# One maximum over two banks of scores in both attentions of a two-layer kernel

## The chip, the cores and the metric

The kernel runs on one core of a Trainium2 chip. The metric is the device time of one execution in microseconds (us). In the profile PE is TensorE (matmul), PEld its weight load, DVE is VectorE, ACT is ScalarE, POOL is GpSimd and SP is SyncE, which issues transfers.

## The reference, cut to what matters

Two layers follow each other on an input of 4 batches of 512 tokens with 128 channels, all in float32. Each layer is a cross-attention to a context of 154 rows and then a mixture of experts. Only the two softmaxes matter here.

```python
# layer 0: 16 heads of 64; the first 150 context rows, and the last 4 in a softmax of their own
s = jnp.einsum('bhid,bhjd->bhij', q, k) * SCALE
p = jax.nn.softmax(s, axis=-1)
o = jnp.einsum('bhij,bhjd->bhid', p, v)
# layer 1: 16 heads of 8; all 154 context rows
scores = jnp.einsum('bnhd,bmhd->bhnm', q, k) * scale
attn = jax.nn.softmax(scores, axis=-1)
out = jnp.einsum('bhnm,bmhd->bnhd', attn, v).reshape(B, N, IMAGE_DIM)
```

Every softmax row needs its maximum before its exponentials can be taken.

## The kernel before

One program holds attention 0, mixture 0, attention 1 and mixture 1, one after the other, with a hand-written instruction order on each engine and semaphores between them. Tokens lie on the 128 partitions: a batch of 512 tokens is 4 tiles `t`. The 16 heads form 4 groups `g` of 4. A batch has 16 slots `(g, i)`, and a slot has four sets of 128 x 150 (attention 0) or 128 x 154 (attention 1) scores. In attention 0 slot `i` is a pair of heads by two token tiles, one tile to a bank of PSUM; in attention 1 it is one head by four tiles, two to a bank. In both a slot fills two banks (its two halves), and successive slots use banks 0, 1 and 2, 3 in turn.

A slot passes through the engines like this. PE writes the scores (`score`, L1089 and L1898), and signals each half. DVE takes the maxima (`scan`, L789 and L1763), negated, into `neg_max`. ACT takes four exponentials (L673 and L1688), each with its row sums, two for a half; it waits for the half's maxima before the first of the two. DVE takes the reciprocals of the sums (`recip`), POOL multiplies the exponentials by them (`norm_head`), PE turns the result a group later (`turn_head`), DVE copies it out of PSUM (`turn_out`), and PE multiplies it with the values (`P` events in attention 0, `mix` in attention 1). PE may write a half again once ACT has finished that half of the slot two before.

Each engine does its queue strictly in order. DVE's body is `scan` of this slot, then `recip` of a slot before, then `turn_out` of a head of the group before, then the events of the previous slot (`use`). ACT's body takes the exponentials of a slot with other work in between: in attention 1 the events of the previous slot stand after the first two exponentials. Among these events are `Q0` to `Q3`, in which PE makes a query block of the next batch, ACT adds a bias out of PSUM into `q1` (L1637), and DVE forms the low part from both (L1739); `K0` and `K1` (keys, L1641 on ACT); `V`, `VR` (values); `W0` to `W3` and `W2` (output product with DVE's addition to `x_tok`); `XN` and `LT`, `GT` and their like (norm and routing). All events of attention 1 share one PSUM bank, so the next event's product waits until the one before was read. `mix_out` (L1670) is ACT's reading of the finished attention output.

Of the kernel before, what the change touches and what calls it, by code (L numbers as in the profile page):

```python
# [25 lines left out]
ALU = mybir.AluOpType  # L26
ACT = mybir.ActivationFunctionType
AX = mybir.AxisListType
# [13 lines left out]
CTX, IPA = 154, 4  # L42
ORG = CTX - IPA
# [117 lines left out]
def program(nc, a, out):  # L161
    stack = ExitStack()

    def sem(name):
        return stack.enter_context(nc.semaphore(name))

    def sb(where, name, shape, dtype=F32):
        return where.enter_context(nc.sbuf_tensor(name, shape, dtype))

    with stack:  # L170
# [27 lines left out]
        neg_max = [sb(stack, f"neg_max{n}", [P, GH, NT]) for n in range(2)]  # L198
# [110 lines left out]
        psum = stack.enter_context(nc.psum_tensor("psum", [P, 8, 512], F32))  # L309
        scores0 = [psum[:, t, 0:2 * ORG].rearrange("p (h j) -> p h j", h=2) for t in range(NT)]  # L310
        scores = [psum[:, 2 * n:2 * n + 2, :].rearrange("p a (h j) -> p (a h) j", h=2) for n in range(2)]
# [37 lines left out]
        scores_ready = sem("scores_ready")  # L349
        scores_scanned = sem("scores_scanned")  # L350
# [50 lines left out]
        scores1_ready = sem("scores1_ready")  # L401
        scores1_scanned = sem("scores1_scanned")
# [319 lines left out]
        def attention0_vector(dve):  # L722
# [65 lines left out]

            def scan(b, g, i):  # L789

                for half in range(2):
                    pair, t = slice(2 * (i // 2), 2 * (i // 2) + 2), 2 * (i % 2) + half
                    dve.wait_ge(scores_ready, 32 * b + (8 * g + 2 * i + half + 1))
                    nc.vector.tensor_reduce(neg_max[g % 2][:, pair, t], scores0[t], AX.X, ALU.max, negate=True)\  # L794
                        .then_inc(scores_scanned, 1)

            def image_shift(b, held, bank, use):

# [76 lines left out]
            def body(b, post, nxt):  # L875
# [5 lines left out]
                for g in range(GROUPS):  # L881
                    for i in range(GH):
                        begun = not (first and g == 0)
                        scan(b, g, i)
                        if i == 2:
                            recip(b, g, 0)
                        elif i == 0 and begun:
                            recip(b, g - 1, 1)

                        for args in turns:  # L890
                            turn_out(*args)
                        for event in waiting:
                            use(event, b, uses, before)
                        waiting = slots[g, i]
                        turns = [(b, g - 1, i)] * begun + [(b, g - 1, GH)] * (begun and i == GH - 1)
                        if first and GH * g + i <= 4:
                            prepare(GH * g + i)
                        if (g, i) == ((1, 3) if first else (1, 1)):
                            image_recip(b)
                        if nxt and (g, i) == (0, 2):  # L900
                            in_first(b + 1)
                        if nxt and (g, i) == (1, 0):
                            in_second(b + 1, var + 1)
                        if post and (g, i) == (3, 1):
                            out_second(b - 1, var + (2 if nxt else 1))
# [816 lines left out]
        def attention1_vector(dve):  # L1722
# [38 lines left out]
                                          work1.rearrange("p (t e) -> p t e", t=NT)[:, :, 0:E1]).then_inc(work1_free, 1)  # L1761

            def scan(b, g, i):  # L1763
                for half in range(2):
                    t = slice(2 * half, 2 * half + 2)
                    dve.wait_ge(scores1_ready, 32 * b + (8 * g + 2 * i + half + 1))
                    nc.vector.tensor_reduce(neg_max[g % 2][:, i, t], scores[i % 2][:, t, 0:CTX], AX.X, ALU.max, negate=True)\  # L1767
                        .then_inc(scores1_scanned, 1)

            def recip(b, g, i):  # L1770
                dve.wait_ge(probs1_ready, 32 * b + (8 * g + 2 * i + 2))
# [12 lines left out]
            def body(b, post, nxt):  # L1784
                begins = isinstance(b, int) and b == 0
                slots, uses, before = layer1_slots(post, nxt), USES1[post, nxt], uses1_before(b)
                vec.begin(base[0] if begins else base[0] + (b - 1) * LN_MARKS)
                waiting, turns = [], []
                for g in range(GROUPS):
                    for i in range(GH):  # L1790
                        begun = not (begins and g == 0)
                        scan(b, g, i)
                        if i:
                            recip(b, g, i - 1)
                        elif begun:
                            recip(b, g - 1, GH - 1)
                        for args in turns:
                            turn_out(*args)
                        for event in waiting:
                            use(event, b, uses, before)  # L1800
                        waiting = slots[g, i]
                        turns = [(b, g - 1, i)] * begun + [(b, g - 1, GH)] * (begun and i == GH - 1)
                        if post and (g, i) == (2, 1):
                            out_second(b - 1, b + 3 * BATCH)
                        if not post:
                            xa_ends[0]((g, i))
                for args in turns:
                    turn_out(*args)
                for event in waiting:
                    use(event, b, uses, before)  # L1810
# [717 lines left out]
```

## Time and profile before

| what | value |
|---|---|
| median of 3 runs (lowest to highest) | 868.33 us (867.69 to 868.69) |
| the profiled execution, its own time | 867.03 us |
| its span in the profile | 865.2 us |
| busy: PE, DVE, ACT, POOL | 778.0, 599.3, 537.3, 454.2 us |

Attention 0 lies at about 25 to 270 us of the span, attention 1 at about 450 to 641 us; between and behind them are the mixtures. A busy share is an average over these stages. The granted clock of TensorE is given as a share of its full 2.4 GHz. "Idle before" a group of instructions is the time in which its engine did nothing, and the name behind it is what ended that time.

### The profile page before, as it was taken

Reading aid. Unit: us, or ns where it says so; the run is one execution under the profiler, and the core shown is the slowest. Engines: PE = TensorE matmul, PEld = TensorE weight load, DVE = VectorE, ACT = ScalarE, POOL = GpSimd, SP = SyncE. Lnnn points to the kernel's source line nnn. Section 1 sums busy time; section 2 is a strip of 40 time slices with the busy share of each in tenths; the row PEclk is TensorE's granted clock in tenths of the full one; section 3 lists DMA queues with packets and bytes.
Section 4 is the critical chain, followed back from the end, with each engine's and each line's share of the span. In section 5 each row is a group of like instructions: output and inputs, shape, how many; then the busy total and the mean of one; then the engine's idle time right before and its main releaser. Section 6 shows DMA issues by size and latency. Waiting matters only on the chain.

```text
span 865.2 us, 14024 instructions
## 1 busy us (share of the span) xinstructions
PE 778.0 (90%) x4169; PEld 579.0 (67%) x4169; DVE 599.3 (69%) x1444; ACT 537.3 (62%) x1656; POOL 454.2 (53%) x556
## 2 busy tenths in 40 slices
PE   8899998998998988999988787887877999999997
PEld 7776675676665766777766565565645777668785
DVE  2567757767573875777856777677747996788785
ACT  1357646645652664555557675757647787768785
POOL 0345453543443874766677675655535444465464
PEclk8879999999999999999995998989899999899999
DMA  9400000300000333323510000000000002222120
GB/s 221 177 1 2 1 1 1 100 1 1 4 1 1 100 98 113 122 97 119 210 60 0 1 2 0 1 0 1 1 1 1 0 1 76 67 67 75 58 76 26
DMA packets 18781, 40.75 MB, mean 47 GB/s; under 512 B 2656, under 2 KB 9056, under 8 KB 18336
## 3 DMA queue, kind: packets, MB, share of 16 engines
q1 hardware_dynamic: 16688, 36.81, 13.2%
q10 hardware_dynamic: 2032, 3.20, 1.5%
q8 instruction: 29, 0.48, 0.2%
q14 instruction: 32, 0.26, 0.1%
HBM read 38.76 MB, written 1.25 MB: 46 GB/s over the span
## 4 chain that ended last, share of the span: by engine, by line
PE 50%; DVE 15%; POOL 13%; issue 12%; ACT 7%; DMA 1%; POOLq 0%; SPq 0%; DVEq 0%; ACTq 0%
POOL h_lo L1401 6%; PE psum L496 6%; PE psum L498 5%; PE psum L497 5%; PE psum L1036 4%; PE psum L1073 3%; PE psum L2105 3%; POOL probs L1562 3%; PE psum L2107 3%; PE psum L2106 3%; PE psum L1052 2%; PE psum L1126 2%; PE psum L1044 2%; ACT probs L1688 2%; PE psum L1925 1%
## 5 line engine op out<-in xcount | busy, mean ns | idle before, releaser
L1688 ACT ACTIVATE probs<-psum,neg_max 128x154 f32<-128x154 f32 x256 | 97.0, 405 | 42.2 <-DVE neg_max L1767 42.1
L1401 POOL TENSOR_TENSOR h_lo<-h,h_hi 128x512 fp32r<-128x512 f32 x68 | 87.8, 1292 | 49.8 <-ACT h_hi L1344 49.6
L673 ACT ACTIVATE probs<-psum,neg_max 128x150 f32<-128x150 f32 x256 | 95.0, 393 | 25.0 <-DVE neg_max L794 25.0
L2245 POOL TENSOR_TENSOR h_lo<-h,h_hi 128x512 fp32r<-128x512 f32 x40 | 54.1, 1352 | 58.1 <-ACT h_hi L2194 57.9
L546 POOL TENSOR_TENSOR rests<-probs,rden 128x88 f32<-128x88 f32 x64 | 21.5, 335 | 100.1 <-DVE rden L822 99.9
L2342 DVE TENSOR_TENSOR h<-psum,shares 128x512 f32<-128x512 f32 x80 | 53.9, 685 | 20.1 <-ACT psum L2184 19.0
L1562 POOL TENSOR_TENSOR probs<-probs,rden 128x512 f32<-128x512 f32 x64 | 66.7, 1042 | 0.0
L548 POOL TENSOR_TENSOR probs<-probs,rden 128x512 f32<-128x512 f32 x64 | 66.7, 1042 | 0.0
L828 DVE COPY probs_t<-psum 128x512 f32<-128x512 f32 x64 | 43.4, 677 | 29.8 <-PE psum L1126 29.8
L1366 ACT ACTIVATE psum<-psum 128x512 f32<-128x512 f32 x64 | 37.2, 582 | 41.5 <-PE psum L498 41.0
L1469 DVE TENSOR_TENSOR gated<-psum,shares 128x512 f32<-128x512 f32 x64 | 44.0, 688 | 24.0 <-ACT psum L1366 23.8
L1767 DVE TENSOR_REDUCE neg_max<-psum 128x2 f32<-128x308 f32 x128 | 54.9, 471 | 7.1 <-PE psum L1912 6.7
L794 DVE TENSOR_REDUCE neg_max<-psum 128x2 f32<-128x300 f32 x128 | 54.4, 463 | 7.7 <-PE psum L498 6.4
L2184 ACT ACTIVATE psum<-psum,b_cols 128x512 f32<-128x512 f32 x80 | 52.5, 658 | 11.5 <-PE psum L498 10.3
L1561 POOL TENSOR_TENSOR rests<-probs,rden 128x104 f32<-128x104 f32 x64 | 23.1, 362 | 69.3 <-DVE rden L1772 68.9
L496 PE MATMUL psum<-xt_bhi,w_both 128*128 (+1 forms) x136 | 56.3, 414 | 3.2 <-DVE h L1474 1.8
L1912 PE MATMUL psum<-keys,q 128*128 128x154 f32 (+1 forms) x256 | 51.3, 323 | 8.2 <-ACT probs L1688 6.2
L1344 ACT ACTIVATE h_hi<-h 128x512 fp32r<-128x512 f32 x68 | 42.6, 626 | 25.9 <-DVE h L1474 22.6
L2194 ACT ACTIVATE h_hi<-h 128x512 fp32r<-128x512 f32 x80 | 49.9, 625 | 11.3 <-DVE h L2342 10.9
L2105 PE MATMUL psum<-h_hi,w2s_hi 128*128 128x512 f32 x128 | 54.1, 423 | 3.0 <-POOL h_lo L2245 2.0
L1688 ACT ACTIVATION_READ_ACCUMULATOR probs<-psum,neg_max 128x1 f32 x256 | 56.6, 221 | 0.0
L1778 DVE COPY probs_t<-psum 128x512 f32<-128x512 f32 x64 | 43.0, 676 | 19.2 <-PE psum L1925 18.9
(262 smaller groups left out, 2341.4 us busy)
## 6 DMA issues: line engine op xcount, KB each, us to landing
shares<-share_dram SPq DMA_DIRECT2D x32, 512.0 KB, 3.7
shares<-share_dram SPq DMA_DIRECT2D x20, 256.0 KB, 3.4
raw<-in_w SPq DMA_DIRECT2D x2, 2048.0 KB, 11.2
raw<-in_w SPq DMA_DIRECT2D x1, 3264.0 KB, 13.0
share_first<-share_dram SPq DMA_DIRECT2D x8, 256.0 KB, 3.4
x_tok<-in_x SPq DMA_DIRECT2D x4, 256.0 KB, 14.7
act<-share_dram SPq DMA_DIRECT2D x4, 256.0 KB, 3.6
out<-x_tok SPq DMA_DIRECT2D x4, 256.0 KB, 3.1
```

The lines of the kernel that those rows point to most:

```text
L496: nc.tensor.matmul(dst, w[0], x[0], start=True, stop=False)
L548: nc.gpsimd.tensor_tensor(rows[:, :, 0:MAIN], rows[:, :, 0:MAIN], r.to_broadcast([P, NT, MAIN]), ALU.mult)\
L673: last = nc.scalar.activation(probs[g % 2][:, head, t, :], scores0[t][:, h, :], ACT.Exp, bias=neg_max[g % 2][:, head, t:t + 1], accum_out= ...
L794: nc.vector.tensor_reduce(neg_max[g % 2][:, pair, t], scores0[t], AX.X, ALU.max, negate=True)\
L1401: nc.gpsimd.tensor_tensor(h0_lo[e % SPLITS][:], h0[e % 2][:], h0_hi[e % SPLITS][:].bitcast(F32), ALU.subtract)\
L1562: nc.gpsimd.tensor_tensor(rows[:, :, 0:MAIN], rows[:, :, 0:MAIN], r.to_broadcast([P, NT, MAIN]), ALU.mult)\
L1688: last = nc.scalar.activation(probs1[g % 2][:, i, t, :], scores[i % 2][:, t, 0:CTX], ACT.Exp, bias=neg_max[g % 2][:, i, t:t + 1], accum_ou ...
L1767: nc.vector.tensor_reduce(neg_max[g % 2][:, i, t], scores[i % 2][:, t, 0:CTX], AX.X, ALU.max, negate=True)\
L2105: nc.tensor.matmul(dst, w[0], h, start=start, stop=False)
L2184: nc.scalar.activation(dst, up1[u % 4], ACT.Gelu_apprx_tanh, bias=b1_cols[:, u:u + 1]).then_inc(gelu_done, 1)
L2245: engine.tensor_tensor(h1_lo[u % 4][:], src[u % 4][:], h1_hi[u % 4][:].bitcast(F32), ALU.subtract)\
L2342: nc.vector.tensor_tensor(h1[u % 4][:], act1_held[u % 2], shares1[:, e % RING1, :], ALU.mult).then_inc(h1_done, 1)
```

## The change

In both attentions `scan` waits until both halves of the slot are written, takes all four sets of maxima in one instruction over the two banks, and raises the semaphore by two. The counts that ACT and PE wait for stay as they are, so ACT's wait for the first half is now ended by the same instruction as that for the second.

```diff
             def scan(b, g, i):
 
-                for half in range(2):
-                    pair, t = slice(2 * (i // 2), 2 * (i // 2) + 2), 2 * (i % 2) + half
-                    dve.wait_ge(scores_ready, 32 * b + (8 * g + 2 * i + half + 1))
-                    nc.vector.tensor_reduce(neg_max[g % 2][:, pair, t], scores0[t], AX.X, ALU.max, negate=True)\
-                        .then_inc(scores_scanned, 1)
+                pair, t = slice(2 * (i // 2), 2 * (i // 2) + 2), 2 * (i % 2)
+                dve.wait_ge(scores_ready, 32 * b + (8 * g + 2 * i + 2))
+                nc.vector.tensor_reduce(neg_max[g % 2][:, pair, t:t + 2].rearrange("p h t -> p t h"),
+                                        psum[:, t:t + 2, 0:2 * ORG].rearrange("p t (h j) -> p t h j", h=2), AX.X, ALU.max,
+                                        negate=True).then_inc(scores_scanned, 2)
...
             def scan(b, g, i):
-                for half in range(2):
-                    t = slice(2 * half, 2 * half + 2)
-                    dve.wait_ge(scores1_ready, 32 * b + (8 * g + 2 * i + half + 1))
-                    nc.vector.tensor_reduce(neg_max[g % 2][:, i, t], scores[i % 2][:, t, 0:CTX], AX.X, ALU.max, negate=True)\
-                        .then_inc(scores1_scanned, 1)
+                dve.wait_ge(scores1_ready, 32 * b + (8 * g + 2 * i + 2))
+                nc.vector.tensor_reduce(neg_max[g % 2][:, i, :], scores[i % 2][:, :, 0:CTX], AX.X, ALU.max, negate=True)\
+                    .then_inc(scores1_scanned, 2)
```

Only DVE's queue changes. Two places of it follow. The first is attention 1, the last group of a batch, in the loop over batches 1 and 2 (a `REGISTER_ALU` there makes the value that the next instruction waits for). Before:

```order
L1766 REGISTER_ALU
L1767 TENSOR_REDUCE neg_max<-psum 128x2
L1766 REGISTER_ALU
L1767 TENSOR_REDUCE neg_max<-psum 128x2
L1772 RECIPROCAL rden<-den 128x4
L1776 REGISTER_ALU
L1778 COPY probs_t<-psum 128x512
L1738 REGISTER_ALU
L1739 SCALAR_TENSOR_TENSOR q<-psum,cols,q 64x512
```

And the same slot now, as the changed kernel has it:

```order
L1764 REGISTER_ALU
L1765 TENSOR_REDUCE neg_max<-psum 128x4
L1770 RECIPROCAL rden<-den 128x4
L1774 REGISTER_ALU
L1776 COPY probs_t<-psum 128x512
L1738 REGISTER_ALU
L1739 SCALAR_TENSOR_TENSOR q<-psum,cols,q 64x512
```

One reduction with four results stands where two with two each stood; what follows it is in the order of before. The second place is attention 0 on DVE, from the end of the routing of one batch into the first slots of the next. Before:

```order
L786 SCALAR_TENSOR_TENSOR route<-route,norm 128x64
L794 TENSOR_REDUCE neg_max<-psum 128x2 x2
L822 RECIPROCAL rden<-den 128x8
L794 TENSOR_REDUCE neg_max<-psum 128x2 x2
L828 COPY probs_t<-psum 128x512
```

And now:

```order
L786 SCALAR_TENSOR_TENSOR route<-route,norm 128x64
L793 TENSOR_REDUCE neg_max<-psum 128x2x2
L822 RECIPROCAL rden<-den 128x8
L793 TENSOR_REDUCE neg_max<-psum 128x2x2
L828 COPY probs_t<-psum 128x512
```

Nothing else moved; 64 slots of each attention lose one instruction each.

## Rows read from the trace of the kernel before

**Rows 1.** Stretches of the span: length, busy of PE, PEld, DVE, ACT, POOL, clock, DMA.
```profile
100.00:160.00 60.00, 55.51 (x391) 40.22 (x393) 42.98 (x130) 35.16 (x153) 27.39 (x52) 1.00 0.04 10
545.00:600.00 55.00, 44.61 (x282) 31.95 (x285) 41.44 (x107) 38.40 (x175) 34.14 (x47) 0.94 0.00 0
```
**Rows 2.** Maxima of attention 1 (L1767): durations min/median/max ns; DVE's wait; who waited.
```profile
L1767 DVE TENSOR_REDUCE neg_max<-psum x128: 447/469/568, 451.6 to 630.1; 128x2 f32<-128x308 f32 x128
...
  PE psum L1912: 6.7, 6
...
  ACT probs L1688: 42.1, 30
```
**Rows 3.** The same view for the maxima of attention 0 (L794).
```profile
L794 DVE TENSOR_REDUCE neg_max<-psum x128: 408/463/473, 25.8 to 255.9; 128x2 f32<-128x300 f32 x128
...
  PE psum L498: 6.4, 8
...
  ACT probs L673: 25.0, 17
```
**Rows 4.** The same view for two other operations of DVE out of PSUM.
```profile
L802 DVE TENSOR_REDUCE img_max<-psum x4: 415/420/425, 49.0 to 214.1; 128x64 f32<-128x256 f32 x4
...
L828 DVE COPY probs_t<-psum x64: 639/681/693, 46.5 to 265.7; 128x512 f32<-128x512 f32 x64
```
**Rows 5.** Timeline, attention 1, last group: start, length us, engine, operation, count, [wait].
```profile
582.74 0.86 DVE L1767 TENSOR_REDUCE neg_max<-psum 128x2 f32<-128x308 f32 x2
...
583.25 0.39 ACT L1688 ACTIVATE probs<-psum,neg_max 128x154 f32<-128x154 f32 x1 [0.59 <-DVE neg_max L1767]
...
584.00 0.69 ACT L1637 ACTIVATE q<-psum,cols 128x512 fp32r<-128x512 f32 x1
...
584.72 0.76 DVE L1739 SCALAR_TENSOR_TENSOR q<-psum,cols,q 64x512 fp32r<-64x512 f32 x1 [0.33 <-ACT q L1637]
...
585.50 0.86 DVE L1767 TENSOR_REDUCE neg_max<-psum 128x2 f32<-128x308 f32 x2
```
**Rows 6.** Timeline, attention 1, third group, where the norm of the last batch falls.
```profile
566.90 0.86 DVE L1767 TENSOR_REDUCE neg_max<-psum 128x2 f32<-128x308 f32 x2
...
569.24 1.00 POOL L528 TENSOR_TENSOR rstd_out<-rstd_out,minus_half 128x4 f32<-128x4 f32 x1
...
571.31 0.86 DVE L1767 TENSOR_REDUCE neg_max<-psum 128x2 f32<-128x308 f32 x2
...
571.82 0.39 ACT L1688 ACTIVATE probs<-psum,neg_max 128x154 f32<-128x154 f32 x1 [2.82 <-DVE neg_max L1767]
...
572.81 1.37 PE L1912 MATMUL psum<-keys,q 128*128 x4 [0.17 <-ACT probs L1688]
```
**Rows 7.** Timeline, attention 1, first group, where the next batch's keys are made.
```profile
547.29 0.39 ACT L1688 ACTIVATE probs<-psum,neg_max 128x154 f32<-128x154 f32 x1 [0.59 <-DVE neg_max L1767]
...
548.04 0.67 ACT L1641 ACTIVATE kf<-psum,cols 128x154 f32<-128x154 f32 x2
...
551.52 0.18 DVE L1772 RECIPROCAL rden<-den 128x4 f32<-128x4 f32 x1 [0.48 <-ACT probs L1688]
```
**Rows 8.** Timeline, attention 0, first slot of a batch.
```profile
143.53 0.39 ACT L673 ACTIVATE probs<-psum,neg_max 128x150 f32<-128x150 f32 x1 [3.99 <-DVE neg_max L794]
...
144.52 0.38 PE L496 MATMUL psum<-k_st,xt_cur 128*128 128x300 f32 x1 [1.98 <-ACT probs L673]
```
**Rows 9.** Chain that ended last, attention 0: start, length us, what.
```profile
91.63 0.73 DVE neg_max L794 x2
...
255.57 0.76 DVE neg_max L794 x2
```
**Rows 10.** Stretches in attention 1, columns as in rows 1.
```profile
568.00:571.50 3.50, 1.61 (x11) 0.99 (x9) 1.64 (x6) 1.00 (x6) 2.24 (x3) 0.93 0.00 0
571.50:577.50 6.00, 5.80 (x22) 4.82 (x23) 5.47 (x15) 5.16 (x25) 3.81 (x6) 0.50 0.00 0
582.50:588.50 6.00, 4.08 (x24) 3.06 (x25) 5.19 (x12) 4.50 (x20) 2.72 (x4) 1.00 0.00 0
```

## The prediction, made before the changed kernel ran

> **What bounds the kernel now.** I read the stretches first. In attention 0 PE is the bound: it is busy for 55.51 of 60 us, DVE for 42.98, ACT for 35.16 [rows 1]. In attention 1 no engine is: PE 44.61 of 55 us, DVE 41.44, ACT 38.40 [rows 1]. Such a stage is set by a chain that runs from engine to engine, so the question is not how much work DVE is spared but which end of a slot's maxima somebody waits for: the end of the first half, which lets ACT start, or the end of both, which lets DVE go on. Next I read who waits for the maxima. ACT did so 30 times, 42.1 us in all, in attention 1 [rows 2] and 17 times, 25.0 us, in attention 0 [rows 3]. Last I followed those waits in the timeline, to see what hangs on ACT afterwards.
>
> **What the new instruction costs.** A half took 463 ns for 300 elements and 469 for 308 [rows 2, 3]. What an element more costs is read from other rows: 256 elements took 420 [rows 4], so 43/44 = 0.98 ns; a copy of 512 took 681 [rows 4], so (681-463)/212 = 1.03 ns. The merged instruction is therefore about 463 + 300 x 1.03 = 772 ns in attention 0 and 469 + 308 x 1.03 = 786 in attention 1; with 0.98 it is 757 and 771. The other bound is that two banks are read like two whole instructions, 2 x 469 = 938. I take the per-element value, since 64 sets of 4 and two sets of 150 give nearly the slope of the plain copy, so grouping seems to cost nothing.
>
> Two numbers follow. The first exponential of a slot can start later by 786 - 469 = 0.32 or 772 - 463 = 0.31 us; I use **0.31** for both (bounds 0.29 and 0.47). DVE is free earlier: the pair took 0.86 us from the first start to the second end [rows 5, 6], so 0.86 - 0.79 = **0.07** (bounds 0.09 gained and 0.08 lost). The pair is shorter than 2 x 0.469 because the second half starts about 0.08 before the first ends. The Trainium skill, "VectorE: DVE Perf Modes", section "The DRAIN you can't avoid", says that the next DVE operation does not start until the pipe of the one before is empty; the 0.86 us speak against it here. By that rule a merge would spare 0.94 - 0.79 = 0.15 us of DVE instead of 0.07, and the sum below would be 1.5 us lower.
>
> **Where the 0.31 us lands, attention 1.** Three patterns repeat, and I counted them slot by slot.
> - Query slots. DVE's maxima start at 582.74, ACT starts its exponentials at 583.25 after 0.59 us of waiting, and after the first two of them comes ACT's bias of the query block at 584.00; DVE waits for that, starts its part at 584.72, and the next maxima at 585.50 follow it at once [rows 5]. So the loop of 585.50 - 582.74 = 2.76 us goes through the first half of the maxima alone; the second half has ended long before DVE's part. All of 0.31 is exposed: two slots in each of the three batches that prepare a next one, 6 places.
> - Key slots. ACT waited 0.59 us, and then runs its exponentials and key activations without a gap from 547.29 until DVE, which waited for them 0.48 us, takes the reciprocal at 551.52 [rows 7]; PE's value product and ACT's next reading hang on that. 3 places.
> - Norm slots. ACT waited 2.82 us until 571.82, and PE's next scores at 572.81 waited for those exponentials by 0.17 us [rows 6]. 3 places.
> - The very first slot of the stage starts in the same way. 1 place.
>
> That is 13 of the 30 waits: 13 x 0.31 = +4.0 us. Behind the other 17, PE or DVE is later than ACT anyway, and the delay lies under their work.
>
> **Where the 0.07 us lands, attention 1.** At 566.90 the maxima stand ahead of the reciprocal which POOL needs before it can do the norm at 569.24, and DVE's norm and the next maxima at 571.31 wait for that [rows 6]. Here the end of both halves counts. This and the first slot of a batch do so in three batches each, and the last two slots of the stage: 8 places, 8 x 0.07 = -0.6 us.
>
> **Attention 0.** The exponentials at 143.53 waited 3.99 us for the maxima, and PE's scores at 144.52 waited 1.98 us for those exponentials [rows 8]: 0.31 exposed. One more batch has the same, so 2 x 0.31 = +0.6. In the chain that ended last the maxima stand 11 times as DVE's own work in a row of DVE's work, the first at 91.63 and the last at 255.57 [rows 9]: 11 x 0.07 = -0.8.
>
> **What is costed at nothing.** In 14 slots DVE waited for PE's scores (6 and 8 times, 6.7 and 6.4 us) [rows 2, 3]. There it now waits for the second half too. In attention 0 that hides under PE, which has 4.5 us idle in 60 [rows 1]; in attention 1 ACT is still busy with the slot before. Should the cover be gone, each costs at most a half's length, 0.47 us, and is one of the reasons for the upper end. What is queued on DVE behind the longer wait are the reciprocal and the copies, for which POOL and PE wait. The waits dropped with the second instruction cost no busy time that the profile shows.
>
> **The sum.** 4.0 - 0.6 + 0.6 - 0.8 = +3.3 us (rounded from 4.03 - 0.56 + 0.62 - 0.77). The profiled execution took 867.03 us, 1.8 of it outside its span of 865.2, and would take 870.3. It lies 1.3 below the median of the runs, 868.33, against which I predict **871.6**. With the bounds of the instruction the sum is 15 x 0.29 - 19 x 0.09 = +2.6 to 15 x 0.47 + 19 x 0.08 = +8.6.
>
> **The rivals.**
> - DVE is the bound, and the kernel gets faster. Place: the slots in which DVE works without a gap. ACT does not wait in 128 - 47 = 81 of the 128 slots (30 + 17 waits) [rows 2, 3]. If the end of both halves counted in all of these and ACT's delays lay under DVE's work, 81 x 0.07 = 5.7 us would be gained: 862.6. With the 15 delays still exposed the sign turns when the end of both halves counts in more than 15 x 0.31 / 0.07 = 66 slots. I find 19, and DVE idles 13.6 of 55 us in attention 1 [rows 1]. The Trainium skill, "VectorE: DVE Perf Modes", section "Rules for kernel authors", asks for the smallest count of DVE operations; this rival is that rule.
> - The delay is absorbed. ACT starts 0.31 late, but something behind it was later still: PE's scores in the norm slots waited by only 0.17, which shows little cover, but a wait further on may take it up. If the 7 places outside the query slots and both of attention 0 go, 6 x 0.31 - 1.3 = +0.5 is left: 868.9.
> - TensorE's clock falls. Before 571.5 PE was busy for 1.61 of 3.50 us, and then the granted clock stood at 0.50, the lower level of 1.2 GHz, for 6 us; in the query slots PE is busy for 4.08 of 6.00 us at 1.00, the full 2.4 GHz [rows 10]. With the change these slots take 6.6 us for the same work. If the clock fell there, the 4.08 us would double, 2.5 us of idle time would take up a part, and about 1.6 us would be added in each of three batches: 871.6 + 4.7 = 876.3. The activity stays nearer to the stretch that kept its clock.
> - The merged instruction costs as much as two whole ones. Then the upper end of the sum holds, 868.33 + 8.6 = 876.9.
>
> **How the numbers follow.** About 0.2%, 1.7 us, is what a measurement of this kernel can tell from no change, so slower begins at 870.1. My forecast (the 0.31 exposed at most of 15 places, 870.0 to 873.2) has a chance of 0.60, of which 0.57 above 870.1; the absorbed delay 0.15; DVE as the bound 0.08; the clock 0.10; two whole instructions 0.07. Slower: 0.57 + 0.10 + 0.07 = 0.74. Within 0.2%: 0.03 + 0.15 = 0.18. Faster: 0.08. The range takes in the forecast, the absorbed delay and the dearer instruction, and leaves out the gain and a good part of the clock: 868.2 to 876.9.
>
> **What would show it right or wrong.** The merged instructions' row: 64 of each attention at 0.77 and 0.79 us (0.94: the last rival). ACT's idle time before its exponentials, ended by the maxima: up from 42.1 us in attention 1 by 13 x 0.31 or more. The loop of the query slots: 2.76 us now, 3.07 then; unchanged, the main step is wrong. The clock in the stretch of the query slots: 1.00 still. Attention 1 longer by 3 to 4 us, attention 0 by less than 1 either way. If the time falls, or if attention 0 changes more than attention 1, the reading of the chain was wrong.

## The result and the profile after

| | before | changed | ratio (95% interval) |
|---|---|---|---|
| median of 20 runs each | 865.02 us | 871.10 us | 1.0056 (1.0036 to 1.0076) |
| the same pair later, 23 and 12 runs | 866.29 us | 870.53 us | 1.0056 (1.0034 to 1.0078) |
| profiled execution, its span | 867.03, 865.2 us | 872.55, 870.6 us | |

The change costs 0.56%, which of 868.33 us is +4.9 us (3.1 to 6.6). The forecast was +3.3, a ratio of 1.0038, near the lower end of what was measured. DVE has less work and the kernel is slower. The page of the changed kernel shows both: engine, busy time, share and instructions; then groups with busy time, mean ns, and idle time before them with what ended it.

```profile
PE 778.1 (89%) x4169; PEld 580.5 (67%) x4169; DVE 593.4 (68%) x1316; ACT 537.3 (62%) x1656; POOL 453.7 (52%) x556
...
L1688 ACT ACTIVATE probs<-psum,neg_max 128x154 f32<-128x154 f32 x256 | 96.8, 402 | 48.1 <-DVE neg_max L1765 47.8
L673 ACT ACTIVATE probs<-psum,neg_max 128x150 f32<-128x150 f32 x256 | 94.8, 391 | 32.0 <-DVE neg_max L793 32.0
```

DVE was busy for 599.3 us before; 128 instructions fewer spare 5.9. ACT's own work is the same, but its idle time ahead of the exponentials is longer: 47.8 us for 42.1 in attention 1, and 32.0 for 25.0 in attention 0. The maxima themselves, in the view that gives duration, the engine's own wait and who waited, answer [rows 2] for attention 1,

```profile
L1765 DVE TENSOR_REDUCE neg_max<-psum x64: 768/796/801, 451.6 to 634.4; 128x4 f32<-128x616 f32 x64
...
  PE psum L1910: 9.8, 9
...
  ACT probs L1688: 47.8, 31
```

and [rows 3] for attention 0:

```profile
L793 DVE TENSOR_REDUCE neg_max<-psum x64: 721/784/785, 27.0 to 256.7; 128x4 f32<-128x600 f32 x64
...
  PE psum L498: 18.1, 21
...
  ACT probs L673: 32.0, 17
```

The merged instruction takes 796 and 784 ns, where a half took 469 and 463. DVE's waits for PE's scores grew from 6.7 to 9.8 and from 6.4 to 18.1 us: it now waits for both halves. The longer waits of attention 0 turn out below to cost nothing, so the sums of a wait view are not yet a price.

The query loop of [rows 5] in the timeline of the changed kernel (start, length, engine, operation, wait):

```profile
586.74 0.80 DVE L1765 TENSOR_REDUCE neg_max<-psum 128x4 f32<-128x616 f32 x1
...
587.57 0.39 ACT L1688 ACTIVATE probs<-psum,neg_max 128x154 f32<-128x154 f32 x1 [0.91 <-DVE neg_max L1765]
...
588.31 0.69 ACT L1637 ACTIVATE q<-psum,cols 128x512 fp32r<-128x512 f32 x1
...
589.03 0.76 DVE L1739 SCALAR_TENSOR_TENSOR q<-psum,cols,q 64x512 fp32r<-64x512 f32 x1 [0.71 <-ACT q L1637]
...
589.82 0.80 DVE L1765 TENSOR_REDUCE neg_max<-psum 128x4 f32<-128x616 f32 x1
```

From maxima to maxima it is 589.82 - 586.74 = 3.08 us, where it was 2.76. ACT waits 0.91 for 0.59, and what DVE saved on the maxima comes back as a longer wait for ACT's bias, 0.71 for 0.33. The chain that ended last says it in one pair of lines; before,

```profile
585.51 0.48 DVE neg_max L1767
```

and now:

```profile
589.82 0.81 DVE neg_max L1765
```

On the chain lies not the work of a slot's maxima but the time until ACT hears of the first result. That time went from one half to both.

Norm slots, third group, answering [rows 6]:

```profile
570.81 0.80 DVE L1765 TENSOR_REDUCE neg_max<-psum 128x4 f32<-128x616 f32 x1
...
573.09 1.01 POOL L528 TENSOR_TENSOR rstd_out<-rstd_out,minus_half 128x4 f32<-128x4 f32 x1
...
575.15 0.80 DVE L1765 TENSOR_REDUCE neg_max<-psum 128x4 f32<-128x616 f32 x1
...
575.99 0.39 ACT L1688 ACTIVATE probs<-psum,neg_max 128x154 f32<-128x154 f32 x1 [2.76 <-DVE neg_max L1765]
...
576.97 0.50 PEld L1910 LDWEIGHTS psum<-keys,q 128*128 128x128 f32 x2 [0.89 <-issue]
576.98 0.71 PE L1910 MATMUL psum<-keys,q 128*128 x2 [0.49 <-ACT probs L1688]
```

From the first maxima to the norm on POOL it was 569.24 - 566.90 = 2.34 and is 2.28: here the end of both halves counts, and 0.06 is gained. From the second maxima to ACT's start it was 0.51 and is 0.84, and PE's wait for those exponentials grew from 0.17 to 0.49: 0.32 lost. The stretches of [rows 1] and [rows 10], moved along with the delay (length, busy time of PE, PEld, DVE, ACT, POOL, granted clock, DMA):

```profile
101.00:161.00 60.00, 55.22 (x387) 40.10 (x379) 41.63 (x114) 34.91 (x152) 27.35 (x52) 1.00 0.04 11
550.00:605.00 55.00, 44.33 (x273) 32.02 (x277) 40.17 (x86) 37.18 (x172) 33.61 (x46) 0.91 0.00 0
...
576.00:582.00 6.00, 5.51 (x26) 4.45 (x28) 5.15 (x11) 5.13 (x25) 4.07 (x6) 0.53 0.00 0
586.50:592.50 6.00, 3.87 (x22) 2.85 (x22) 4.45 (x9) 4.17 (x19) 2.71 (x4) 1.00 0.00 0
```

In the query slots the granted clock is still 1.00, its upper level. Over the stretch of attention 1 it is 0.91 for 0.94; more on that below.

### The profile page after: what moved, and what is told of

It reads as the page before. It is cut to its first block, busy times and chain, and to the rows that moved or that the text cites. A ratio compares the mean times of both kernels' runs of the same rounds, so it can differ in the third digit from the quotient of the medians.

```text
span 870.6 us, 13991 instructions
## 1 busy us (share of the span) xinstructions
PE 778.1 (89%) x4169; PEld 580.5 (67%) x4169; DVE 593.4 (68%) x1316; ACT 537.3 (62%) x1656; POOL 453.7 (52%) x556
## 4 chain that ended last, share of the span: by engine, by line
PE 49%; DVE 14%; POOL 13%; issue 13%; ACT 8%; DMA 1%; POOLq 0%; SPq 0%; DVEq 0%; ACTq 0%
POOL h_lo L1401 6%; PE psum L496 6%; PE psum L498 6%; PE psum L497 6%; PE psum L1036 3%; PE psum L1073 3%; PE psum L2103 3%; POOL probs L1562 3%; PE psum L2105 3%; PE psum L2104 3%; ACT probs L1688 3%; PE psum L1126 2%; PE psum L1052 2%; PE psum L1044 2%; DVE neg_max L1765 1%
## 5 line engine op out<-in xcount | busy, mean ns | idle before, releaser
L1688 ACT ACTIVATE probs<-psum,neg_max 128x154 f32<-128x154 f32 x256 | 96.8, 402 | 48.1 <-DVE neg_max L1765 47.8
L793 DVE TENSOR_REDUCE neg_max<-psum 128x4 f32<-128x600 f32 x64 | 49.7, 778 | 18.7 <-PE psum L498 18.1
L1765 DVE TENSOR_REDUCE neg_max<-psum 128x4 f32<-128x616 f32 x64 | 50.8, 794 | 10.7 <-PE psum L1910 9.8
L2192 ACT ACTIVATE h_hi<-h 128x512 fp32r<-128x512 f32 x80 | 49.9, 624 | 11.2 <-DVE h L2340 10.9
## 6 DMA issues: line engine op xcount, KB each, us to landing
raw<-in_w SPq DMA_DIRECT2D x2, 2048.0 KB, 11.2
```

What stands on the lines that cost most here:

```text
L1688: last = nc.scalar.activation(probs1[g % 2][:, i, t, :], scores[i % 2][:, t, 0:CTX], ACT.Exp, bias=neg_max[g % 2][:, i, t:t + 1], accum_ou ...
L1765: nc.vector.tensor_reduce(neg_max[g % 2][:, i, :], scores[i % 2][:, :, 0:CTX], AX.X, ALU.max, negate=True)\
```

## The experiments

Each us below is the ratio's distance from 1 times the median of the kernel before on the same chip in the same hour (864.81, 866.23 or 866.29 us).

**Attention 1 alone, and attention 0 alone.** Each takes one half of the change's diff; the other attention keeps its two instructions.

```diff
-                    dve.wait_ge(scores1_ready, 32 * b + (8 * g + 2 * i + half + 1))
-                    nc.vector.tensor_reduce(neg_max[g % 2][:, i, t], scores[i % 2][:, t, 0:CTX], AX.X, ALU.max, negate=True)\
-                        .then_inc(scores1_scanned, 1)
+                dve.wait_ge(scores1_ready, 32 * b + (8 * g + 2 * i + 2))
+                nc.vector.tensor_reduce(neg_max[g % 2][:, i, :], scores[i % 2][:, :, 0:CTX], AX.X, ALU.max, negate=True)\
+                    .then_inc(scores1_scanned, 2)
```

> The merged maxima in attention 1 alone; attention 0 keeps two instructions. Theory (the later end of the first half, 0.31 us, exposed at 13 places, against 8 x 0.07 gained): +3.4 us on the kernel before, nearly all of the changed kernel's difference of about +4.9; ACT's idle time before its exponentials in attention 1 up from 42.1 to about 47 us. Rival A (DVE is the bound, the first half's end doesn't matter): 8 to 64 x 0.07 less, -0.6 to -4.5 us. Rival B (the loss lies in attention 0 as much as in attention 1): about +2.5.

Measured: 869.81 us, ratio 1.0040 (1.0010 to 1.0071), +3.5 us (0.9 to 6.1).

```diff
-                    dve.wait_ge(scores_ready, 32 * b + (8 * g + 2 * i + half + 1))
-                    nc.vector.tensor_reduce(neg_max[g % 2][:, pair, t], scores0[t], AX.X, ALU.max, negate=True)\
-                        .then_inc(scores_scanned, 1)
+                dve.wait_ge(scores_ready, 32 * b + (8 * g + 2 * i + 2))
+                nc.vector.tensor_reduce(neg_max[g % 2][:, pair, t:t + 2].rearrange("p h t -> p t h"),
...
+                                        negate=True).then_inc(scores_scanned, 2)
```

> The merged maxima in attention 0 alone; attention 1 keeps two instructions. Theory: PE is busy for 55.5 of 60 us there, so little follows: 2 x 0.31 - 11 x 0.07 = -0.2 us by the prediction, +0.3 by the slot times of the changed kernel's trace; between -0.8 and +0.8 either way. Rival (the loss lies in attention 0 as much as in attention 1): about +2.5 us. Rival (DVE is the bound there): 64 x 0.07 = -4.5 us.

Measured: 863.55 us, ratio 0.9997 (0.9967 to 1.0027), -0.3 us (-2.9 to +2.3). The loss lies in attention 1. In attention 0, 64 instructions fewer bring nothing that can be measured, and ACT's longer waiting (31.8 us in this trace for 25.0) costs nothing that can be either.

**The late signal without the merge.** Two instructions stay, but the first half's result is told only with the second's. The same edit was made in attention 0.

```diff
-                    nc.vector.tensor_reduce(neg_max[g % 2][:, i, t], scores[i % 2][:, t, 0:CTX], AX.X, ALU.max, negate=True)\
-                        .then_inc(scores1_scanned, 1)
+                    last = nc.vector.tensor_reduce(neg_max[g % 2][:, i, t], scores[i % 2][:, t, 0:CTX], AX.X, ALU.max, negate=True)
+                last.then_inc(scores1_scanned, 2)
```

> Both attentions keep their two instructions of a half each, but both halves are signalled to ACT by the second one. DVE's work is that of the kernel before; only ACT's start is later, by the pair's 0.86 less the first half's 0.47 = 0.39 us in place of 0.31. Theory (the lost early signal is the whole cause): 15 x 0.39 = +5.9 us, and none of the gains of DVE's shorter work, so slower than the changed kernel by 1 to 2 us. Rival (the larger instruction itself is the cause: its length, its two banks, its wait for both halves): no change, 0 +- 1 us. Rival (the clock does most of it, by chance of phase): something in between, with the granted clock of the last groups below that of before.

Measured: 872.66 us, ratio 1.0095 (1.0064 to 1.0125), +8.2 us (5.5 to 10.8). It loses at least as much as the changed kernel (+4.9, 3.1 to 6.6) although no instruction was merged, so the loss needs neither the larger instruction nor its two banks: the lost early signal alone brings it. The expected 5.9 lies inside the interval; since 8.2 is well above it, the edit was run in attention 1 alone as well.

> Attention 1 alone keeps two instructions but signals both halves with the second one; attention 0 as before. The same edit in both attentions gave +8.2 us where 5.9 had been expected. Theory: 13 x 0.39 = +5.1 us. If attention 1 is where the surplus lies, +7 to +8; if attention 0 is, about +5 here and 3 there.

Measured: 874.25 us (6 runs), ratio 1.0103 (1.0078 to 1.0129), +8.9 us (6.8 to 11.2). The surplus over 5.1 is in attention 1, and its trace shows part of where it comes from. The loop of the query slots is as it should be: 588.23 - 585.09 = 3.14 us, 0.38 more than 2.76.

```profile
585.09 0.86 DVE L1767 TENSOR_REDUCE neg_max<-psum 128x2 f32<-128x308 f32 x2
...
585.99 0.39 ACT L1688 ACTIVATE probs<-psum,neg_max 128x154 f32<-128x154 f32 x1 [0.98 <-DVE neg_max L1767]
...
588.23 0.86 DVE L1767 TENSOR_REDUCE neg_max<-psum 128x2 f32<-128x308 f32 x2
```

But at two other places a single step of about 1.6 us stands in its slot times. At the first, in the first slots of the third batch, the stretches of this kernel,

```profile
541.50:545.00 3.50, 3.50 (x15) 1.70 (x15) 1.97 (x6) 2.33 (x12) 2.14 (x5) 0.50 0.00 0
```

and of the kernel before are:

```profile
541.00:544.50 3.50, 3.50 (x23) 2.04 (x24) 2.22 (x8) 2.34 (x12) 2.01 (x5) 1.00 0.00 0
```

PE is busy all the time in both, but at a granted clock of 0.50 it gets through 15 matmuls where it did 23. At the second place, near 600 us, the clock is again 0.50 for 1.00. Without these two steps (1.60 and 1.55) the exponentials of that execution fall behind by 7.85 - 3.15 = 4.7 us over attention 1, near the 5.1 of the theory; smaller steps of the clock the other way, up to 0.8, are still in it. This accounts for one execution. The mean granted clock of the six runs, 0.942 for 0.947 in the kernel before, agrees with such stretches in the others, but no trace of them shows it, and whether the late signal brings the stretches is open.

**Place against number.** In attention 1, sixteen merges in the four slots that the prediction named, and then the other 48 alone (the two branches exchanged):

```diff
+                if (g, i) in ((0, 2), (2, 2), (3, 2), (3, 3)):
+                    dve.wait_ge(scores1_ready, 32 * b + (8 * g + 2 * i + 2))
+                    nc.vector.tensor_reduce(neg_max[g % 2][:, i, :], scores[i % 2][:, :, 0:CTX], AX.X, ALU.max, negate=True)\
+                        .then_inc(scores1_scanned, 2)
+                else:
...
```

> Attention 1 alone, and merged only in the four slots of a batch that the prediction named: third slot of the first group (keys), third of the third group (norm), last two of the last group (queries); 16 merged instructions in place of 64, the other 48 slots keep two. Theory (place decides): 12 x 0.31 = +3.7 us, as much as all 64 of attention 1 or slightly more, since the gains elsewhere are missing. Rival (every merge costs alike, for example by its longer wait): 16/64 of what attention 1 alone costs, about +0.9 to +1.2 us.

Measured: 869.13 us, ratio 1.0042 (1.0016 to 1.0068), +3.6 us (1.4 to 5.9).

> The complement of the run with four slots: in attention 1 the four named slots of a batch keep two instructions and the other twelve are merged, 48 in place of 16; attention 0 as before. Theory (place decides): at these places the later start lies under other work and DVE gains little, so -0.6 to +0.6 us, the very first slot of the stage (0.31) among it. Rival (every merge costs alike): 48/64 of the 3.5 us that attention 1 alone cost, +2.6. Rival (the wait for the second half costs in the slots where PE is late): +1 to +2.

Measured: 866.59 us, ratio 1.0004 (0.9981 to 1.0027), +0.3 us (-1.6 to +2.3). Sixteen merges cost about what all 64 of attention 1 cost, the other 48 nothing that can be measured. If every merge cost alike, the two would have come out at about +1 and +2.6, each outside its interval. The 48 also lengthen DVE's waits for PE (9.7 us for 6.7) and hold the very first slot, so the wait for the second half costs nothing that can be measured. The third slot of a batch's first group shows how a delay stays. DVE's timeline in the four-slot kernel,

```profile
497.95 0.80 DVE L1766 TENSOR_REDUCE neg_max<-psum 128x4 f32<-128x616 f32 x1
...
500.97 0.18 DVE L1778 RECIPROCAL rden<-den 128x4 f32<-128x4 f32 x1 [0.66 <-ACT probs L1688]
...
501.68 0.85 DVE L1773 TENSOR_REDUCE neg_max<-psum 128x2 f32<-128x308 f32 x2
```

and in the kernel before:

```profile
497.79 0.86 DVE L1767 TENSOR_REDUCE neg_max<-psum 128x2 f32<-128x308 f32 x2
...
500.49 0.18 DVE L1772 RECIPROCAL rden<-den 128x4 f32<-128x4 f32 x1 [0.28 <-ACT probs L1688]
...
501.19 0.85 DVE L1767 TENSOR_REDUCE neg_max<-psum 128x2 f32<-128x308 f32 x2
```

It goes in 0.16 late and comes out 0.49 late, because the reciprocal waits 0.38 longer for ACT, which began later and had no gap since. Done for every slot, this is the table of steps: how much later the maxima of a slot start than in the kernel before, us, worked out from the starts in the traces. Batches are counted from 0 here, as in the code.

```
batch, slot    changed   attention 1   four slots   other slots
1  (0,2)        1.42        0.71          0.17         0.63
1  (1,0)        1.74        1.03          0.48         0.63
1  (2,2)        1.64        0.93          0.47         0.54
1  (3,0)        1.96        1.27          0.79         0.81
2  (3,2)        4.00        2.07          1.12         2.21
2  (3,3)        4.32        2.39          1.43         2.21
3  (0,0)        4.63        2.71          1.75         2.20
```

Wherever one of the four slots is merged, about 0.31 is added and stays: in the four-slot kernel at all 12 places of the first three batches, and in the last batch at the norm slot and in part (0.2) at the third slot of the first group. In the kernel with the other slots these places don't add anything that lasts: the 0.27 between (2,2) and (3,0) is gone by the third slot of the next batch, where its maxima are 0.59 late. The step to its 2.21 is no merge: PE was still at half clock (0.50) there from 575 to 581, where the kernel before had 1.00 again from 578. What lies between the rows shown is moved by the clock in the other direction too: in 4 us moved along with each kernel's delay PE is busy throughout, at 0.50 in the kernel before (526 to 530), at 0.57 with the four slots (526.5 to 530.5) and at 0.72 with attention 1 alone (527 to 531), and behind that stretch their delays are smaller by 0.4 and 0.9 us.

**The query slots alone.** The same edit with `(g, i) in ((3, 2), (3, 3))`.

> Merged only in the last two slots of a batch in attention 1, 8 instructions, of which the 6 of the first three batches stand in the loop that makes the next batch's queries. Theory (the loop grows from 2.76 to 3.07 us, and all of it stays): 6 x 0.31 = +1.9 us. Rival (the delay is taken up by a wait further on): 0 to +0.6. Rival (the loop's idle PE time lets the clock fall): over +3, with a granted clock of 0.50 in the query slots of the trace.

Measured: 866.66 us, ratio 1.0011 (0.9990 to 1.0032), +1.0 us (-0.9 to +2.8). By time alone this is inconclusive: 1.9, 0.6 and 0 all lie inside. In its trace the six steps are there, 0.32 each, and the granted clock did not fall in those slots, so the clock rival is out for them; the timing can't resolve 1.9 us against a kernel whose runs spread over 11 us in that hour.

**Merged only where it was expected to be free.** All of attention 0 but the first slot of a batch; in attention 1 the other slots as above, without the very first.

```diff
+                if (g, i) == (0, 0):
...
+                if (g, i) in ((0, 2), (2, 2), (3, 2), (3, 3)) or (isinstance(b, int) and b == 0 and (g, i) == (0, 0)):
+                    for half in range(2):
...
+                else:
+                    dve.wait_ge(scores1_ready, 32 * b + (8 * g + 2 * i + 2))
```

> Merged wherever the prediction saw no delay on the path: in attention 0 all but the first slot of a batch, in attention 1 all but the four named slots and the very first slot of the stage; 107 of the 128 slots. Theory: -0.6 to +0.5 us, not distinguishable from the kernel before; if the gains of 0.07 at 19 places hold, -1.3. Rival (merging costs something everywhere): +1.5 to +3. Rival (DVE's freed time counts in most slots): -4 or more.

Measured: 866.54 us, ratio 1.0003 (0.9983 to 1.0023), +0.3 us (-1.5 to +2.0). 107 instructions fewer on DVE, and no time gained: the best choice of places only avoids the loss.

**Taking something else out of the loop.** If the loop of the query slots runs from the first half through ACT's two exponentials and bias to DVE's part, then moving the bias ahead of the second exponential must shorten it, with the maxima as before:

```diff
-                            if t == 1:
+                            if t == (0 if (g, i) in ((3, 2), (3, 3)) else 1):
```

> Maxima as in the kernel before, two instructions. In the last two slots of a batch in attention 1 ACT's event of the previous slot, there the bias of a query block, stands after the first exponential in place of the second. Theory (the loop of the query slots runs from the first half of the maxima through ACT's exponentials and bias to DVE's part): one exponential with its reading, 0.37 us, leaves the loop; PE's product, ready at 583.72, then ends the wait, so the bias starts 0.28 earlier: loop 2.48 in place of 2.76 us, 6 x 0.28 = -1.7 us on the kernel before. Rival (DVE's own work or PE is what sets these slots): loop and time unchanged, 0 to +0.5 us.

Measured: 864.21 us, ratio 0.9978 (0.9960 to 0.9996), -1.9 us (-3.5 to -0.3). The timeline of DVE in that kernel:

```profile
581.48 0.86 DVE L1767 TENSOR_REDUCE neg_max<-psum 128x2 f32<-128x308 f32 x2
582.38 0.18 DVE L1772 RECIPROCAL rden<-den 128x4 f32<-128x4 f32 x1
582.47 0.66 DVE L1778 COPY probs_t<-psum 128x512 f32<-128x512 f32 x1
583.23 0.76 DVE L1739 SCALAR_TENSOR_TENSOR q<-psum,cols,q 64x512 fp32r<-64x512 f32 x1
584.02 0.86 DVE L1767 TENSOR_REDUCE neg_max<-psum 128x2 f32<-128x308 f32 x2
```

and of ACT:

```profile
582.51 0.69 ACT L1637 ACTIVATE q<-psum,cols 128x512 fp32r<-128x512 f32 x1
```

The loop is 584.02 - 581.48 = 2.54 us for 2.76, near the expected 2.48, and DVE no longer waits for ACT's bias in it. Now DVE works there nearly without a gap and is the next limit. This version is faster than both kernels of the change. Merging the maxima on top of it was not tried; by the same chain the bias would be late again.

**The changed kernel again.**

> The changed kernel itself once more, on the chip and in the hour of the run beside it. By the steps counted in the traces of the runs with parts of the change (15 or 16 steps of 0.31, some 0.07 given back): +3.3 to +4.4 us from the chain alone; the first comparison gave +4.9 (3.1 to 6.6). If the clock adds to it, its mean granted clock is again lower than that of the kernel before (0.945 against 0.949 as the mean of the runs so far).

Measured: 870.53 us, ratio 1.0056 (1.0034 to 1.0078), +4.9 us; the mean granted clock of its runs is 0.944, that of the kernel before in the same hour 0.948.

## Why the prediction held, and where it missed

- **The price of the instruction** held: 784 and 796 ns for a forecast of 772 and 786, far from the 938 of two whole ones. The first exponential of a slot comes 0.32 later, forecast 0.31. DVE's pair went from 0.86 to 0.80, a gain of 0.06, forecast 0.07. The Trainium skill, "VectorE: DVE Perf Modes", section "The DRAIN you can't avoid", was weighed too narrowly: that section goes on to say that a next operation which isn't held starts earlier, and the pair's 0.86 us agrees with that sentence.
- **The places in attention 1** held, shown by the four slots (+3.6 us) against the other 48 (+0.3), and by the late signal, which costs +8.2 without any merge. The count was short: key and norm slots had each been counted in three batches, but the norm slot costs 0.31 in all four and the key slot 0.2 in the last one too; the very first slot kept 0.2 of its 0.31. That is 13 x 0.31 + 0.2 + 0.2 = +4.4, not +4.0.
- **The gains in attention 1** (8 x 0.07) were too large. In the slot times about 0.05 a batch is left, 0.2 in all, since the slots in which the end of both halves counts are followed by others in which ACT's start does.
- **Attention 0** came out as small as forecast, +0.3 by the slot times of the changed kernel and -0.3 by time alone (-2.9 to +2.3) for -0.2, but its two terms failed. Of the two exposed places one gave its 0.31 back a few slots on in this trace; as that place moves by 0.27 in the trace with attention 1 alone, where attention 0 is as before, the +0.3 is no better known than to that. The 11 gains are not there. The prediction took maxima that stand on the chain as DVE's own work to mean that a shorter pair shortens the kernel. In the slot times the later starts of the exponentials, up to 0.8 us, are all gone at the next slot in which PE is late, and gains go the same way. The step that failed is counting a place on the chain as a gain without asking what is late next.
- **The wait for the second half at no cost** held: with attention 0 alone DVE's longer waits (18.8 us for 6.4) change nothing that can be measured, and neither do the 48 other slots.
- **The sum**, by the steps as the traces show them, is 4.4 - 0.2 + 0.3 = +4.5 us. The forecast was 3.3, the timing says 4.9 (3.1 to 6.6). The term that was mis-sized most is the gain of 0.07 at 19 places, of 1.3 us, of which 0.2 was found.
- **DVE as the bound** fell: 107 merges where none costs bring nothing (+0.3, -1.5 to +2.0), where 5.7 us were to be gained. That was the rule of smallest count, the Trainium skill, "VectorE: DVE Perf Modes", section "Rules for kernel authors". Another rule fits: the Trainium skill, "Perfetto Trace Analysis", section "Optimizing Scalar/DVE Operations", says that where these engines aren't saturated but leave other engines idle, breaking instructions up may let work be done sooner. The runs agree: DVE is busy for 68% of the span, and one instruction in place of two cost 0.56%.
- **The absorbed delay** fell: the key and norm steps stay to the end of the stage.
- **The clock** did not fall in the query slots themselves, where the rival had put it: 1.00 in the changed kernel. But right behind those of the second batch its trace has a half-clock stretch that the kernel before has not. There the changed kernel has

```profile
544.00:548.00 4.00, 4.00 (x15) 1.33 (x13) 1.37 (x4) 2.33 (x12) 2.99 (x5) 0.57 0.00 0
```

  and the kernel before:

```profile
541.00:545.00 4.00, 4.00 (x25) 2.46 (x26) 2.64 (x9) 2.34 (x12) 2.51 (x5) 1.00 0.00 0
```

  PE gets through 15 matmuls for 25, and the exponentials fall 1.4 us further behind, which the sum of the steps leaves out. The second trace of the changed kernel has such a stretch at 550 to 553.4 us, of which 0.2 stays, and the late signal in attention 1 the one at 541.5 to 545 shown above; attention 1 alone, the four slots and the late signal in both attentions have none there. The mean granted clock over the runs was 0.945 and 0.944 for the changed kernel in its two comparisons, 0.945 with attention 1 alone, 0.945 and 0.942 with the late signals, against 0.947 to 0.949 for the kernel before in three hours. Among runs of one kernel 0.001 goes with 0.3 to 0.7 us, so some 1.5 us of a loss may go with it. The four slots lost 3.6 us at 0.948 for 0.949, so a loss of that size does not need it. Whether the later starts bring the clock down is open: no run separates the two.

## What to carry to other kernels

Before two instructions are merged, ask which consumer waits for the first one's result: a merge lowers the producer's work, but its first result comes as late as its last. Count only the places where that consumer's delay is still there when the next loop begins, and count a gain only where the producer is late for whoever waits next. Where a loop hands work round between engines, the order of the operations in it can bring more than a shorter operation, as the bias moved ahead of one exponential did.

## What the runs showed of the hardware

Of one kernel, the one before, in one hour, single runs lay between 859.13 us at a mean granted clock of 0.956 and 871.85 at 0.942. The half-clock stretches fall at other places in other executions (from 544 and from 550 us in the two of the changed kernel) and move a slot by up to 1.6 us, five times a step of this change. Two single traces can therefore not be subtracted as wholes; the steps of 0.31, which come back to within 0.02 from kernel to kernel, can be counted.
